# Attention in a fused four-layer kernel: the products and transposes of one shared PSUM bank cut into stationary parts of 32 columns and moved in the order of TensorE

### What does this kernel compute?

```python
q, k, v = x @ Wq, x @ Wk, x @ Wv                  # x: (16, 512, 128)
latent_kv = (k + v) @ W_down_kv
k_rec, v_rec = latent_kv @ W_up_k, latent_kv @ W_up_v
scores = einsum('bhqd,bhkd->bhqk', heads(q), heads(k_rec)) * scale * decay
out = einsum('bhqk,bhkd->bhqd', softmax(scores), heads(v_rec))
x = x + layernorm(out.reshape(B, S, 128) @ Wo)
```

### What was edited?

The transposes and the row products of bank `M` (`tiles_T`, `columns_T`, `rows`) no longer use a stationary part of 128 columns. Each is cut into four matmuls of 32 stationary columns, which write 32 partitions each; the transposes become ordinary matmuls against the identity. In the tables every step of TensorE in a steady turn becomes an even one: v from 3, 5 to 4, 6; xT from 7 to 8; q from 11, 13 to 10, 12; the second key piece from 21 to 22; headsT from 23 to 24; rows from 27, 29 to 28, 30; OT0 from 31 to 32, which is step 0 of the next turn. So each piece stands right behind a weighted group, and two scores follow it. VectorE's steps move along, and some of its statistics by a step or more. The queries and keys already used parts of 32 columns.

```diff
-        TURNS = dict(v=((3, 5), (6,)), xT=((7,), (8,)), q=((11, 13), (14, 15)), OT1=((16,), (17, 18, 19)),
-                     k=((20, 21), (22,)), headsT=((23,), (24,)), rows=((27, 29), (30,)), OT0=((31,), (32, 33, 34)))
+        TURNS = dict(v=((4, 6), (7,)), xT=((8,), (9,)), q=((10, 12), (14, 15)), OT1=((16,), (17, 18, 19)),
+                     k=((20, 22), (23,)), headsT=((24,), (25,)), rows=((28, 30), (31,)), OT0=((32,), (33, 34, 35)))
...
-                    PE_STEPS[t].setdefault(n, []).append((name, k))
+                    PE_STEPS.setdefault((t + n // TILES, n % TILES), []).append((t, name, k))
...
             def tiles_T(src):
                 for c in range(NT):
-                    mm = pe.transpose(M[:, tile_of(core, c)], src[:, c, :], core.ident[:])
+                    for j in range(D // VC):
+                        mm = pe.matmul(M[VC * j:VC * (j + 1), tile_of(core, c)], src[:, c, VC * j:VC * (j + 1)],
+                                       core.ident[:], start=True, stop=True, skip_group_check=True)
                 return mm
 
             def columns_T(src):
                 for c in range(NT):
-                    mm = pe.transpose(M[:, tile_of(core, c)], src[:, tile_of(core, c)], core.ident[:])
+                    for j in range(P // VC):
+                        at = slice(c * P + VC * j, c * P + VC * (j + 1))
+                        mm = pe.matmul(M[VC * j:VC * (j + 1), tile_of(core, c)], src[:, at], core.ident[:],
+                                       start=True, stop=True, skip_group_check=True)
                 return mm
 
             def rows(lhsT, w, some=range(NT)):
                 for c in some:
-                    mm = pe.matmul(M[:, tile_of(core, c)], lhsT[:, tile_of(core, c)], w[:], start=True, stop=True)
+                    for j in range(P // VC):
+                        at = slice(c * P + VC * j, c * P + VC * (j + 1))
+                        mm = pe.matmul(M[VC * j:VC * (j + 1), tile_of(core, c)], lhsT[:, at], w[:],
+                                       start=True, stop=True, skip_group_check=True)
                 return mm
...
-                    for step in PE_STEPS[t].get(n, ()):
-                        if step == ("v", 0):
-                            begin_M(at("v"), lambda: rows(xnT, core.Wvr, LEFT))
...
+                    for b, name, k in PE_STEPS.get((t, n), ()):
+                        at, some = USE[b, name], (LEFT, RIGHT)[k]
+                        if k == 0:
+                            pe.wait_ge(m_free, at)
+                        if name == "v":
+                            mm = rows(xnT, core.Wvr, some)
...
+                        if k == 1 or name not in ("v", "rows", "q", "k"):
+                            mm.then_inc(m_full, 1)
```

More of the change, by code:

```diff
@@ L366, in attention @@
         FIRST = dict(xT=1, q=2, v=3, xT1=4, q1=5, k1=6)
-        LAST_TURNS = dict(OT1=((6,), (7, 8, 8)), headsT=((9,), (10,)), rows=((11, 12), (13,)), OT0=((21,), (22, 23, 23)))
-        TURNS = dict(v=((3, 5), (6,)), xT=((7,), (8,)), q=((11, 13), (14, 15)), OT1=((16,), (17, 18, 19)),
-                     k=((20, 21), (22,)), headsT=((23,), (24,)), rows=((27, 29), (30,)), OT0=((31,), (32, 33, 34)))
[L370 to L374, removed]
+        LAST_TURNS = dict(OT1=((6,), (7, 8, 8)), headsT=((10,), (11,)), rows=((12, 14), (15,)), OT0=((22,), (23, 24, 24)))
+        TURNS = dict(v=((4, 6), (7,)), xT=((8,), (9,)), q=((10, 12), (14, 15)), OT1=((16,), (17, 18, 19)),
+                     k=((20, 22), (23,)), headsT=((24,), (25,)), rows=((28, 30), (31,)), OT0=((32,), (33, 34, 35)))
+        FIRST_TURNS = dict(v=((4, 6), (7,)), xT=((18,), (19,)), q=((20, 22), (23, 24)), k=((26, 28), (30,)),
+                           OT0=((32,), (33, 34, 35)))
+        SECOND_TURNS = dict(v=((4, 6), (7,)), OT1=((8,), (9, 10, 11)), headsT=((12,), (14,)), xT=((16,), (17,)),
+                            q=((18, 20), (22, 23)), rows=((24, 26), (27,)), k=((28, 30), (31,)),
+                            OT0=((32,), (33, 34, 35)))
         def turns(t):
@@ L381, in turns @@
             return {name: at for name, at in TURNS.items() if t < B - 2 or name not in ("xT", "q", "k")}
-        USE, PE_STEPS, DVE_STEPS = {}, [{} for _ in range(B)], {}
+        USE, PE_STEPS, DVE_STEPS = {}, {}, {}
         for t in range(B):
@@ L700, in rows @@
                 for c in some:
-                    mm = pe.matmul(M[:, tile_of(core, c)], lhsT[:, tile_of(core, c)], w[:], start=True, stop=True)
-                return mm
[L704 to L709, removed]
+                    for j in range(P // VC):
+                        at = slice(c * P + VC * j, c * P + VC * (j + 1))
+                        mm = pe.matmul(M[VC * j:VC * (j + 1), tile_of(core, c)], lhsT[:, at], w[:],
+                                       start=True, stop=True, skip_group_check=True)
+                return mm
             LEFT, RIGHT = range(NT // 2), range(NT // 2, NT)
@@ L773, in body @@
                             weighted(SUMS + m, 1 - p)
-                    for step in PE_STEPS[t].get(n, ()):
-                        if step == ("v", 0):
-                            begin_M(at("v"), lambda: rows(xnT, core.Wvr, LEFT))
[L777 to L784, removed]
-                                pe.wait_ge(const, 32)
[L786 to L800, removed]
@@ new lines, in body @@
+                    for b, name, k in PE_STEPS.get((t, n), ()):
[4 more added lines that the diff above has]
+                            mm = rows(xnT, core.Wvr, some)
+                        if name == "OT1":
+                            pe.wait_ge(o_free, b * HALVES)
+                            mm = columns_T(Osb)
+                        if name == "headsT":
+                            mm = tiles_T(heads_out)
+                        if name == "rows":
+                            if b == 1 and k == 0:
+                                pe.wait_ge(const, 32)
+                            mm = rows(heads_outT, core.Wo, some)
+                        if name == "xT":
+                            pe.wait_ge(xn_done, b + 3)
+                            mm = tiles_T(xn)
+                        if name == "q":
+                            mm = columns(core.Wq, some)
+                        if name == "k":
+                            mm = columns(core.Wkr, some)
+                        if name == "OT0":
+                            pe.wait_ge(o_free, b * HALVES + 1)
+                            mm = columns_T(Osb)
+                        if k == 1 or name not in ("v", "rows", "q", "k"):
+                            mm.then_inc(m_full, 1)
@@ L1022, in body @@
                         out_norm.small_step(v, t - 2, n - 9, p=p)
-                    if n in (13, 14) and not more:
-                        op = statistics(t - 1, n - 13, USE[t, "rows"])
-                        if n == 14:
+                    if n in (16, 17) and not more:
+                        op = statistics(t - 1, n - 16, USE[t, "rows"])
+                        if n == 17:
                             op.then_inc(out_norm.steps, 1)
-                    if n in (15, 16, 17) and not more:
-                        out_norm.small_step(v, t - 1, n - 15, p=1 - p)
+                    if n in (18, 19, 20) and not more:
+                        out_norm.small_step(v, t - 1, n - 18, p=1 - p)
                     if n in (12, 13) and t < B - 3:
@@ L1034, in body @@
                         joined.small_step(v, t + 3, (16, 20, 21).index(n), core.in_mean, p=1 - p)
-                    if n in (23, 25) and t >= 2:
-                        if n == 23:
+                    if n in (22, 24) and t >= 2:
+                        if n == 22:
                             out_norm.wait_added(v, t - 2)
-                        next_norm.half_stats(v, t - 2, X[:, t - 2], (n - 23) // 2)
+                        next_norm.half_stats(v, t - 2, X[:, t - 2], (n - 22) // 2)
                     if n in (26, 27, 28) and t >= 2:
```

### What did one profiled run look like?

How to read it: one execution, slowest core, us unless ns; L and a number is a source line. 1 busy time by engine, 2 the same in 40 slices (tenths; PEclk the granted TensorE clock), 3 DMA queues, 4 the chain that set the end, 5 groups by cost and what they waited for, 6 DMA issues and landing times. The chain is left out here.

```text
span 1269.5 us, 25576 instructions
## 1 busy us (share of the span) xinstructions
PE 1153.3 (91%) x7489; PEld 510.2 (40%) x7528; DVE 960.9 (76%) x2935; ACT 911.2 (72%) x1372; POOL 650.4 (51%) x1102
## 2 busy tenths in 40 slices
PE   4979999999999999996999578999989999999994
PEld 1222222222222222223666366777634344443432
DVE  5757888888888887775788986466467888888874
ACT  3968999999999999995566590555545666676564
POOL 4525666666666666343555330234134566666534
PEclk9989999999999999998999789999979999999998
DMA  5665555666666656504940021000000000000001
GB/s 152 138 124 105 106 116 113 114 116 115 112 114 112 121 113 112 110 15 118 236 142 0 1 79 55 1 1 0 1 1 1 9 18 8 17 8 17 16 11 33
DMA packets 71727, 88.31 MB, mean 70 GB/s; under 512 B 10368, under 2 KB 65190, under 8 KB 66022
## 3 DMA queue, kind: packets, MB, share of 16 engines
q1 hardware_dynamic: 69326, 85.81, 32.3%
q10 hardware_dynamic: 2296, 1.25, 0.4%
HBM read 63.83 MB, written 31.59 MB: 75 GB/s over the span
## 5 line engine op out<-in xcount | busy, mean ns | idle before, releaser
L644 ACT ACTIVATE a_probs<-a_S 128x1024 f32<-128x1024 f32 x512 | 494.9, 1033 | 42.2 <-DVE a_S L838 35.2
L838 DVE TENSOR_TENSOR a_S<-a_S,a_tables 128x256 f32<-128x256 f32 (+1 forms) x512 | 286.0, 561 | 107.0 <-PE a_S L673 101.3
L680 PE MATMUL a_O<-a_probs,a_V 128*32 128x512 f32 x2048 | 274.7, 608 | 1.7 <-ACT a_probs L644 0.2
L673 PE MATMUL a_S<-a_Qs,a_Ks 48*128 48x512 bf16 x1024 | 187.3, 388 | 12.5 <-issue 6.7
L673 PEld LDWEIGHTS a_S<-a_Qs,a_Ks 48*128 48x128 bf16 x1024 | 43.6, 93 | 250.7 <-ACT a_probs L644 196.5
L2418 ACT ACTIVATE e_hid<-e_H 128x512 f32<-128x512 f32 x128 | 69.4, 594 | 49.1 <-PE e_H L2526 49.1
L2107 ACT ACTIVATE g_hid<-g_H,w_b 128x512 f32<-128x512 f32 x64 | 44.0, 687 | 56.7 <-PE g_H L2139 56.7
L2524 PE MATMUL e_H<-e_gated,w_We 64*128 64x512 f32 x256 | 73.2, 648 | 1.2 <-ACT e_hid L2418 1.2
L246 POOL TENSOR_TENSOR after_rstd<-after_var,next_half 128x4 f32<-128x4 f32 x15 | 15.1, 1009 | 109.2 <-DVE after_var L206 109.2
L680 PEld LDWEIGHTS a_O<-a_probs,a_V 128*32 128x32 f32 x2048 | 40.4, 108 | 76.3 <-issue 68.9
L2535 PE MATMUL e_O<-e_hid,w_We 128*64 128x512 f32 x256 | 68.7, 609 | 0.4 <-ACT e_hid L2418 0.4
(11 more groups left out here) (449 smaller groups left out, 2444.3 us busy)
## 6 DMA issues: line engine op xcount, KB each, us to landing
a_parts_dram<-a_parts SPq DMA_DIRECT2D x62, 192.0 KB, 5.8
a_Qs<-a_parts_dram SPq DMA_DIRECT2D x60, 192.0 KB
m_taps_by_step<-h_taps SPq DMA_DIRECT2D x8, 1024.0 KB, 13.2
m_taps<-m_taps_by_step SPq DMA_DIRECT2D x8, 1024.0 KB, 5.0
a_Qs<-a_parts_dram SPq DMA_DIRECT2D x60, 128.0 KB
a_parts_dram<-w_first_parts SPq DMA_DIRECT2D x32, 192.0 KB, 5.3
a_Ks<-a_parts_dram SPq DMA_DIRECT2D x30, 192.0 KB
a_Qs<-a_parts_dram SPq DMA_DIRECT2D x68, 64.0 KB
```

The source lines that it names most:

```text
L644: act.activation(probs[n % KEPT][:], slot(t, n)[:], ACT.Exp).then_inc(exped, 1)
L673: mm = pe.matmul(slot(t, n)[:, par, :], Ks[p][rows, pr, kb * P:(kb + 1) * P], Qs[p][Q_OF(kb)][rows, pr, :], start=True, stop=True)
L680: mm = pe.matmul(O[VC * j:VC * (j + 1), :], V[q][:, kb, HG * g + j, :], probs[(2 * m + j // 2) % KEPT][:, j % 2, :], start=(m % FILL == 0) ...
L838: v.tensor_tensor(s[:, :, where], s[:, :, where], wide, ALU.mult).then_inc(corrected, 1)
```

### How long did it take before?

| What | Value |
|---|---|
| median of 3 executions | 1274.06 us (1273.99 to 1277.49) |
| the profiled execution | 1271.31 us, its span 1269.5 us |
| TensorE busy over the span | 1153.3 us (91%) |
| VectorE, ScalarE, GpSimd busy | 960.9 (76%), 911.2 (72%), 650.4 us (51%) |
| TensorE's granted clock in seven attention turns | 1.00 in each |
| length of a steady attention turn | 33.5 to 33.6 us |

### What happened to the run time?

New time over old: 1.0141, so slower.

| | median | against the kernel before |
|---|---|---|
| before | 1274.03 us (1273.73 to 1277.49) | |
| changed | 1292.05 us (1288.14 to 1294.02) | ratio 1.0141, 95% interval 1.0116 to 1.0166 |

The change made the kernel slower by 18 us. In the two traces the stretch from the first score to the last small product of the attention grew from 553.55 us (31.61 to 585.16) to 568.57 us (34.42 to 602.99). That is 15.0 of the 20.1 us by which the profiled spans differ; 2.8 lie ahead of the first score, where transposes in parts stand too (two of them took 1.94 and 1.93 us for 1.12 and 1.09), and 2.3 behind the attention, where the change touches nothing.

A forecast was written before the change was run, and what follows sets the result against it. TensorE was taken to set the pace (33.06 of 33.50 us a turn), ScalarE's 31.72 as floor. Net -1.1 us a turn, counted as 0.8 over 14.5 turns, gave about -12 us: 1262 us, range 1248 to 1273.

The forecast's parts named there:

- The unit costs: TensorE, attention turn: weighted group 0.88 us before a 32-column product, two scores 0.53, row piece 0.55, transpose 0.9 to 1.1.
- -1.1 us of TensorE's work: Attention turn, net: query and key pieces -0.7 us, row products -1.3, four transposes +0.9.
- 0.3 us for the burst: Allowance per turn: weighted group, transpose and two scores last 2.4 us, two exponentials 1.95, with three score buffers between.
- 0.8 us as time won: Part of the net 1.1 us a turn counted as gain, over some 14.5 full turns: about -12 us.
- the same sum: TensorE's savings and costs added over an attention turn, net about -1.1 us.
- The other side that it named: Attention transposes bound by matmul number: at 2 us each, 4 us more a turn; half gives about 1286 us; slower, chance 0.13.
- its price for that side: About 1286 us for the kernel if half of the extra 4 us a turn on the four transposes came true.

### Why was the prediction wrong?

**The main cause.** The kernel became slower because the four transposes of a turn became ordinary matmuls in parts. Each takes 0.99 us for 0.57, and with the weighted group ahead of it and the two scores behind it makes a burst of 2.41 us, longer than the exponentials that ScalarE has in store (about 1.93 us). With the transposes alone put back to 128 stationary columns, in the new order, the kernel took 1275.43 us in place of 1292.05 (1.0013 of the kernel before, 0.9994 to 1.0033). With GpSimd's two subtractions per query or key piece replaced by fills that read nothing, transposes in parts took 1286.09 us and whole ones 1260.72. In the old order, with everything in parts, the kernel took 1292.84 us; there TensorE was busy 34.43 us of a turn of 34.63, so the price was its own work and not a wait.

**The unit costs were right.** The prediction read from starts in the trace that a weighted group takes 0.88 us when a product in parts of 32 columns follows it and 1.00 when a score does, and two scores in a row 0.53. It estimated 0.55 us for a row piece in parts and 0.9 to 1.1 us for a transpose. The trace after shows 0.88, 0.54, 0.55 and 0.99. The group's 0.88 for 1.00 us agrees with the Trainium skill, "TensorEngine Tiling (Array Packing)", Key Properties: changing the tiling mode, not just the tile, drains the engine. A transpose in parts is an ordinary matmul here, with 32 records for 4. That fits the Trainium skill, "TensorEngine Tiling (Array Packing)", Gotcha 2: column tiling and the transpose mode for float32 exclude each other on TRN2; no run tried the pair.

**The step that failed.** The prediction added these costs over a turn to -1.1 us of TensorE's work, took off 0.3 us for the burst, and counted 0.8 us as time won. The work did fall, and by as much as forecast: added up from such starts it is about 32.6 us in a turn before (groups 15 x 1.00 + 0.88, scores 6 pairs of 0.53 and 20 alone of 0.32, row pieces 4 x 0.65, query and key pieces 4 x 0.57, transposes 2.3) and 31.5 in the changed turn (4 bursts of 2.41, 8 with a shorter piece of 0.88 + 0.55 + 0.54 = 1.97, 4 with none of 1.53). Yet the turn grew by 1.06 us, from 33.50 to 34.56; the other 3 us of it are waits. Gains and losses in different places of a turn don't add like that. With three score buffers TensorE is at most two tiles ahead of ScalarE, about 1.93 us of exponentials. So behind each of the four bursts of 2.41 us or more ScalarE idled 0.32 to 0.51 us, 1.7 us a turn. With GpSimd's subtractions left out these four idle times were still there (0.40 to 0.51 us); with whole transposes besides, they were gone, and idle times of 0.23 and 0.38 us were left in a turn of 32.60. Where a piece is short or none stands, TensorE is through in 1.5 to 2.0 us and then waits for a buffer (pairs of scores stretch from 0.54 to 0.93 us). What was saved there could not pay for the transposes.

Counted burst by burst, with the larger of TensorE's and ScalarE's time in each, a turn comes to at least 4 x 2.41 + 8 x 1.97 + 4 x 1.93 = 33.1 us, to which ScalarE's two copies of 0.48 us add up to 1.0; by this estimate there was at most 0.4 us to win on 33.50. With whole transposes, whose burst is 2.12 us, the same count gives 32.0 to 32.9. Without GpSimd's subtractions the two turns measured 34.13 and 32.60 us, so the count is close.

**What it did not see: VectorE beside GpSimd.** The order alone, with transposes and row products whole, should have gained by the same sum; it took 1279.85 us, 6.4 more than before. VectorE does tiny operations between two corrections, and some of them wait for a subtraction of GpSimd to end: one on 128x4 elements took 1.11 us, ending with the subtraction, where its neighbour took 0.15. In the new order two scores are ready together, so such a wait holds up a score that is already there, and ScalarE idled 0.63 us behind one. With GpSimd's subtractions replaced by fills that read nothing, the new order with whole transposes and row products in parts took 1260.72 us and the old order 1268.55: a gain of 7.8 us where with the subtractions it lost 2.0. So about 10 us of what the order and the row pieces saved were lost beside these subtractions. With the fills, the mean of that operation is 155 ns for 889. The trace agrees with the Trainium skill, "SBUF — State Buffer", SBUF: two separate sides: a VectorE operation with two SBUF inputs and a GpSimd operation that reads SBUF take a shared pair of ports for a whole instruction, and the later one fully blocks.

The subtractions are why the order with whole transposes brought nothing; they are not why the changed kernel is slower. With the fills in both, the changed kernel took 1286.09 us and the kernel before 1268.55, 17.5 us apart for 18.0 with the subtractions.

**The other side that it named** was right in direction and wrong in its reason: the prediction let the kernel become slower if the small matmuls were bound by their number, at about 2 us a transpose. They were not; at 0.99 us, inside the forecast, it became slower all the same. Nor does its price for that side, about 1286 us for 2 us a turn more, follow from its own sum: over 14.5 turns that is 29 us on 1262, so 1291.

**What stays open.** How the 10 us divide between the waits themselves and GpSimd's shorter chain; why transposes in parts cost 25.4 us without the subtractions (1286.09 for 1260.72) and 16.6 with them; and 2.8 us ahead of the first score and 2.3 us behind the attention in the profiled executions, which no run isolates. In the profile of the changed kernel TensorE's granted clock was 0.50 (1.2 GHz, the lower of its two levels) from 24 to 40 us, after 8 us in which the engine was busy for 2.55, where it was 1.00 before; the steady turns compared here had 1.00 in both.

### What carries over to other kernels?

Where two engines pass tiles through a few buffers, don't net an engine's savings over a stage: lay its work out burst by burst against what the buffers hold, and take the longer of the two engines in each. Cutting a float32 transpose into stationary parts turns it into ordinary matmuls and took 0.99 us for 0.57 here, while the same cut made an ordinary product shorter (0.55 for 0.65 us); the forms are worth pricing one by one. When work is moved on one engine, look at which small operations of a second engine come to stand between two results that are now ready together, and what a third engine does at that moment.

### What did the runs show of the hardware?

A VectorE operation on 128x4 elements took 1.11 us beside a GpSimd subtraction of 1.16 us, and 0.15 us elsewhere; corrections of 128x512 in PSUM in the same stretch kept their 0.7 us. A float32 transpose of four blocks takes 0.57 us as four records of 128 stationary columns, and 0.99 us as 32 records of 32 columns, as many streamed columns as a weighted group has in 8 records, and nearly the same time (0.88 to 1.00 us): among these forms with 32 stationary columns the time went by columns, not by records.
